# A twelve-block fp32 network on one core: stage seams overlapped, four banks for the first projections, experts copied on chip

**Profile.** One profiled execution on the slowest core, in us unless ns is written; L12 is line 12 of the kernel. 1 busy time (PEld: TensorE's weight loads), 2 busy tenths in 40 slices (PEclk: granted clock), 3 DMA queues, 4 the chain that ended last, 5 costly groups with the idle time before them and its releaser, 6 DMA issues.

```text
span 2105.7 us, 36738 instructions
## 1 busy us (share of the span) xinstructions
PE 1726.3 (82%) x13696; PEld 902.9 (43%) x13696; DVE 1291.6 (61%) x2587; ACT 1169.0 (56%) x2722; POOL 611.3 (29%) x759
## 2 busy tenths in 40 slices
PE   5997889798898979889588885968999676899976
PEld 1555345533355425543244332323554352355435
DVE  4775478545776467745477267636878445678844
ACT  3565355543465536565256554554888635388862
POOL 2552155300544035410255103313332031333202
PEclk9999999999899989999679696986999988699997
DMA  4000000000000000000252000005443020544303
GB/s 174 17 17 7 0 16 17 12 0 1 16 12 17 1 11 17 17 1 0 45 99 50 1 1 0 0 18 110 89 97 74 2 80 8 111 97 94 76 2 100
DMA packets 55272, 79.21 MB, mean 38 GB/s; under 512 B 6004, under 2 KB 38996, under 8 KB 54584
## 3 DMA queue, kind: packets, MB, share of 16 engines
q1 hardware_dynamic: 52536, 68.47, 14.8%
q0 software_dynamic: 2560, 8.39, 1.3%
HBM read 50.59 MB, written 16.88 MB: 32 GB/s over the span
## 4 chain that ended last, share of the span: by engine, by line
PE 58%; DVE 16%; ACT 13%; issue 7%; DMA 3%; POOL 3%; SPq 0%; DVEq 0%; POOLq 0%; ACTq 0%
PE ps L195 53%; ACT arena L583 4%; DVE arena L1331 2%; PE ps L476 2%; ACT arena L1310 2%; DVE arena L654 2%; ACT arena L260 1%; ACT arena L262 1%; DVE arena L697 1%; DVE arena L1078 1%; DMA arena<-scratch 1%; DMA arena<-arena 1%; PE ps L1226 1%; PE ps L568 1%; DVE arena L1340 1%
## 5 line engine op out<-in xcount | busy, mean ns | idle before, releaser
L195 PE MATMUL ps<-arena 32*64 32x128 f32 (+10 forms) x10192 | 720.8, 317 | 123.6 <-ACT arena L1310 27.5
L195 PEld LDWEIGHTS ps<-arena 128*18 128x18 f32 (+6 forms) x10192 | 409.0, 127 | 430.1 <-issue 118.9
L1331 DVE TENSOR_REDUCE arena<-ps 128x2 f32<-128x512 f32 x512 | 322.4, 685 | 108.9 <-PE ps L195 106.9
L1310 ACT ACTIVATE arena<-ps 128x512 f32<-128x512 f32 (+1 forms) x640 | 333.8, 575 | 78.8 <-PE ps L195 70.2
L195 PE MATMUL ps<-arena,w_L0f 128*128 128x512 f32 (+3 forms) x800 | 340.0, 555 | 36.1 <-ACT arena L303 14.5
L583 ACT ACTIVATE arena<-ps,arena 128x128 f32<-128x128 f32 x512 | 226.5, 460 | 132.1 <-DVE arena L699 132.1
L195 PE MATMUL ps<-arena,const 128*128 128x512 f32 (+1 forms) x528 | 187.5, 652 | 48.5 <-DVE arena L1759 21.8
L195 PEld LDWEIGHTS ps<-arena,w_L0f 128*128 128x128 f32 (+2 forms) x800 | 143.0, 195 | 170.8 <-issue 126.5
L779 POOL TENSOR_TENSOR arena<-arena 128x512 f32<-128x512 f32 x128 | 133.0, 1046 | 238.2 <-DVE arena L671 238.2
L654 DVE TENSOR_TENSOR arena<-ps,arena 128x1024 f32<-128x1024 f32 x128 | 153.2, 1205 | 22.9 <-PE ps L195 22.9
L594 ACT ACTIVATE arena<-ps 128x512 f32<-128x512 f32 x128 | 76.8, 600 | 127.5 <-DVE arena L654 124.7
(11 more groups left out here) (227 smaller groups left out, 2178.2 us busy)
## 6 DMA issues: line engine op xcount, KB each, us to landing
scratch<-arena SPq DMA_DIRECT2D x40, 384.0 KB, 2.8
arena<-scratch SPq DMA_DIRECT2D x80, 192.0 KB
arena<-scratch SPq DMA_DIRECT2D x80, 128.0 KB
arena<-arena SPq DMA_DIRECT2D x64, 128.0 KB, 2.3
arena<-scratch SPq DMA_DIRECT2D x80, 88.0 KB
w_L0f<-in_L0f SPq DMA_DIRECT2D x2, 1557.0 KB, 12.1
arena<-arena SPq DMA_DIRECT2D x80, 12.0 KB
const<-in_const SPq DMA_DIRECT2D x1, 1276.0 KB, 7.4
```

Of the source, the lines that this page charges most:

```text
L195: return self.nc.tensor.matmul(o, lhsT, rhs, start=start, stop=stop, skip_group_check=True)
L1310: S.activation(self.pt[g % 4][:, e, 0:both], ps[:, self.shifted_bank(2 * g + e), 0:both], ACT.Exp, scale=self.scale).then_inc(self.exped.s ...
L1331: o = V.tensor_reduce(mx, ps[:, self.score_bank(s), :].rearrange("p (t s) -> p t s", t=2), AXX, ALU.max)
```

**Starting point.**

| what | value |
|---|---|
| median of three runs | 2112.74 us |
| the profiled execution's own time | 2107.44 us |
| its span | 2105.7 us |
| mean granted TensorE clock, as a share of full speed | 0.904 |

**Computes.**

```python
x = x + 0.5 * L0_ffn(norm(x));  x = x + L0_attn(norm(x));  x = x + 0.5 * L0_ffn(norm(x))
x = x + 0.5 * L1_ffn(norm(x));  x = x + L1_attn(norm(x));  x = x + 0.5 * L1_ffn(norm(x))
x = x + 0.5 * L2_ffn(norm(x));  x = x + L2_attn(norm(x));  x = x + 0.5 * L2_ffn(norm(x))
x = x + 0.5 * L3_ffn(norm(x));  x = x + L3_attn(norm(x));  x = x + 0.5 * L3_ffn(norm(x))

# L0_ffn: two layers of
h = shift_token(x)                       # upper 64 features come from the token before
q, k, v = split(h @ wqkv)                # 8 heads of 64
q, k = rotary_xpos(l2norm(q) * qs, l2norm(k) * ks)
x = x + local_attention(q, k, v) @ wo    # windows of 64
h = layernorm(shift_token(x)) * lg + lb
a, g = split(h @ w1 + b1);  x = x + (a * gelu(g)) @ w2 + b2

# L3_ffn
n1 = _ln(x, ln1_g, ln1_b)                # 2 gated attentions of 16 heads, q/k/v of 8
x = x + einsum('bmtd,bm->btd', mha_out, softmax(mean(n1) @ mha_rw + mha_rb))
n2 = _ln(x, ln2_g, ln2_b)
topk_p, topk_i = top_k(softmax(mean(n2) @ ffn_rw + ffn_rb), 2)   # 2 of 8 experts for each of 8 sequences
x = x + sum_k(topk_p * (gelu(n2 @ fw1[topk_i]) @ fw2[topk_i]))
```

**Patch.** L0Norm makes the next stage's rotation tables and its first shift; the first L0Glu of each pair does the same for the second L0Attend. L0Attend's first eight blocks go through banks 0 to 3, with a fourth product buffer, and the first two value tiles move behind them. L1Attend and L3Attend project units 0 and 1 between the steps of the norm, L3Attend with its two norms interleaved. At the end of L1Attend and L3Attend, chunks 0 to 2 of the norm of a following Spike or L3Experts are made. L3Experts loads all eight experts on chip in place of the gather, and VectorE copies each chosen one to its tile, at a column read into a register.

```diff
 class L0Norm(Stage):
     def scalar(self, eng, ch):
...
+        n.wait_done(eng, 0)
+        self.attend.shift_low(eng, 0)
+        n.invert(eng, 3)
     def vector(self, eng, ch):
-        self.norm.vector(eng, ch)
+        n = self.norm
+        for x in range(4):
+            self.attend.make_table(x)
+        n.finish(eng, ch, 0)
+        n.wait_done(eng, 0)
+        self.attend.shift_high(eng, 0)
+        for c in range(1, NCHUNK):
+            n.finish(eng, ch, c)
 class L0Attend(Stage):
+    def block_bank(self, n):
+        return n % 4 if n < self.BLOCKS else 4 + (n // 2 + 1 + n % 2) % 2
+    def prod_at(self, n):
+        if n < self.BLOCKS:
+            return (self.prod + [self.spare])[n % 4], 2 * ((n - 4) // 2 + 1)
+        return self.prod[(n + 1) % 3], 2 * ((n - 3) // 2 + 1)
...
-        self.read(eng, n - (2 if second else 0))
-        self.wait_ge(eng, self.v_copied, z - 1 if second else z - 2)
+        if n < self.BLOCKS:
+            self.read(eng, n - 3)
+        else:
+            self.read(eng, n - (2 if second else 0))
+            self.wait_ge(eng, self.v_copied, z - 1 if second else z - 2)
 class L0Glu(Stage):
...
+                if u == 8 and self.attend is not None:
+                    self.attend.shift_low(eng, 0)
...
+            if 7 <= u < 11 and self.attend is not None:
+                self.attend.make_table(u - 7)
+            if u == 11 and self.attend is not None:
+                self.attend.shift_high(eng, 0)
 class SmallHeads(Stage):
+    NORM_CENTERS, NORM_MEANS, NORM_INVERTS, NORM_FINISHES = (4, 6, 12), (8, 10, 14), (9, 11, 15), (10, 12, 16)
...
     def heads_tensor(self, eng):
+            c = self.norm_at(s, self.NORM_CENTERS)
+            if c is not None:
+                n = self.next.norm
+                self.wait_ge(eng, self.topped, HEADS * U)
+                self.wait_ge(eng, self.added, PER * (c + 1))
+                self.wait_ge(eng, n.done, c - 1)
+                n.center(c)
 class L1Attend(SmallHeads):
     def tensor(self, eng, ch):
-        self.norm.tensor(eng)
+        n.center(0)
+        n.center(1)
+        n.mean(eng, 0)
+        n.center(2)
+        n.mean(eng, 1)
+        n.center(3)
...
+        self.project(eng, 0)
+        n.mean(eng, 2)
+        n.mean(eng, 3)
+        self.project(eng, 1)
 class L3Attend(SmallHeads):
     def scalar(self, eng, ch):
-        self.first.scalar(eng)
-        self.norm.scalar(eng)
+        f.square(eng, 0)
+        f.square(eng, 1)
+        f.invert(eng, 0)
+        f.square(eng, 2)
+        f.invert(eng, 1)
+        n.square(eng, 0)
+        f.square(eng, 3)
+        n.invert(eng, 0)
+        f.invert(eng, 2)
+        n.square(eng, 1)
+        f.invert(eng, 3)
+        self.bias(eng, 0)
...
 class L3Experts(Stage):
     def tensor(self, eng, ch):
-        self.norm.tensor(eng)
+        self.norm.center(3)
+        self.norm.mean(eng, 3)
...
-    def gpsimd(self, eng, ch):
-        G = self.k.nc.gpsimd
-        self.wait_ge(eng, self.rows_ready, 1)
-        for n in range(TOP_K * BATCH):
-            b, x = n // TOP_K, n % TOP_K
-            rows = self.row_no[:, x * BATCH + b:x * BATCH + b + 1]
-            eng.indirect_dma_start(self.chosen[n], None, self.k.ins["experts"], bass.IndirectOffsetOnAxis(ap=rows, axis=0)).then_inc(self.arrived[n].sem, 16)
+    def pick_expert(self, eng, n):
+        i = n % TOP_K * BATCH + n // TOP_K
+        at = eng.value_load(self.row_no[0:1, i:i + 1], min_val=0, max_val=(EXPERTS - 1) * EXPERT_N)
+        self.k.nc.vector.tensor_copy(self.chosen[n], self.experts[:, bass.ds(at, EXPERT_N)]).then_inc(self.picked.sem, 1)
+
+    def sync(self, eng):
+        for e in range(EXPERTS):
+            eng.dma_start(self.experts[:, e * EXPERT_N:(e + 1) * EXPERT_N], self.k.ins["experts"][e * P:(e + 1) * P]).then_inc(self.arrived.sem, 16)
```

More of the change, by code:

```diff
@@ L198 @@
 class Stage:
+    takes_norm = ahead = False
     def __init__(self, k, name):
@@ L226, in sync, with follow, __init__ @@
         pass
+    def follow(self, stage):
+        pass
 class Norm(Stage):
-    def __init__(self, k, src, dst, eps, sq, sd, scale=None, shift=None):
+    def __init__(self, k, src, dst, eps, sq, sd, scale=None, shift=None, centers=(0, 2, 4, 6), means=(1, 3, 5, 7), tag="norm"):
         super().__init__(k, "norm")
+        self.tag = tag
+        self.centers, self.means = centers, means
         self.src, self.dst, self.eps, self.sq, self.sd, self.scale, self.shift = src, dst, eps, sq, sd, scale, shift
@@ L515, in tensor @@
                 self.glu.norm.mean(eng, 0)
+            if G == -1:
+                for v in range(2):
+                    self.value(eng, v)
             if c is not None:
@@ L681, in vector @@
         k, ps, V, l = self.k, self.k.ps, self.k.nc.vector, self.l
[L682 to L690, removed]
         for G in self.steps():
             c = self.normed_at(G)
+            if G == -1:
+                for v in range(2):
+                    self.value_copy(eng, v)
             if self.live(G):
@@ L1004 @@
 class Spike(Stage):
+    takes_norm = True
     def __init__(self, k):
@@ L1020, in tensor @@
         k, ps, mm = self.k, self.k.ps, self.k.mm
-        self.norm.tensor(eng)
+        if self.ahead:
+            self.norm.center(3)
+        else:
+            self.norm.tensor(eng)
         if self.r == 0:
@@ L1024, in tensor @@
         for c in range(NCHUNK):
-            self.norm.wait_done(eng, max(c, 1))
+            self.norm.wait_done(eng, max(c, 0 if self.ahead else 1))
             for j in range(4):
@@ L1028, in tensor @@
                 mm(ps[:, j, :], k.wp("L1f", "fcT")[:, j * P:(j + 1) * P], self.h[:, chunk(c)]).then_inc(self.up.sem, 1)
+            if self.ahead and c == 0:
+                self.norm.mean(eng, 3)
             if c >= 2:
@@ L1051, in scalar @@
         k, ps, S = self.k, self.k.ps, self.k.nc.scalar
-        self.norm.scalar(eng)
+        if self.ahead:
+            self.norm.square(eng, 3)
+        else:
+            self.norm.scalar(eng)
         for c in range(NCHUNK):
+            if self.ahead and c == 1:
+                self.norm.invert(eng, 3)
             self.wait_ge(eng, self.down, c - 1)
@@ L1065, in vector @@
         k, V = self.k, self.k.nc.vector
-        self.norm.vector(eng, ch)
+        if not self.ahead:
+            self.norm.vector(eng, ch)
         for c in range(NCHUNK):
+            if self.ahead and c == 1:
+                self.norm.finish(eng, ch, 3)
             cs = chunk(c)
@@ L1085, in vector, with normed_ahead @@
         self.add(eng, NCHUNK - 1)
+    def normed_ahead(self, eng, ch):
+        pass
     def add(self, eng, c):
@@ L1160, in quad_at, with norm_at, follow @@
         return w if s % 4 == 0 and 0 <= w < self.QUADS * self.units else None
+    def norm_at(self, s, steps):
+        t = s - HEADS * self.units
+        return steps.index(t) if self.next is not None and t in steps else None
+    def follow(self, stage):
+        if stage.takes_norm:
+            self.next, stage.ahead = stage, True
+            stage.norm.centers, stage.norm.means = (0, 1, 0, 6), (5, 5, 5, 7)
     def score_bank(self, s):
@@ L1176, in wait_out, with project, bias @@
         self.wait_ge(eng, self.added, (u + 1) // self.members)
+    def project(self, eng, u):
+        k, ms, bs = self.k, self.member(u), self.tokens(u)
+        self.wait_ge(eng, self.biased, u)
+        self.last_norm.wait_done(eng, 3 if u >= 2 else 0)
+        for y, name in enumerate(("wq", "wk")):
+            o = k.mm(k.ps[:, 7, y * SEQ:(y + 1) * SEQ], k.wp(self.group, name)[:, ms], self.h[:, bs])
+        o.then_inc(self.projected.sem, 1)
+    def bias(self, eng, u):
+        k = self.k
+        self.wait_ge(eng, self.projected, u + 1)
+        self.wait_ge(eng, self.low, u - 1)
+        for y, name in enumerate("qk"):
+            o = k.nc.scalar.activation(self.qk[u % 2][:, y, :], k.ps[:, 7, y * SEQ:(y + 1) * SEQ], ACT.Identity, bias=k.C(f"{name}{self.tag}_{u % self.members}"))
+        o.then_inc(self.biased.sem, 1)
     def heads_tensor(self, eng):
@@ L1188, in heads_tensor @@
                 self.wait_out(eng, k - 4)
-                if u == 1:
+                if u == 2:
                     self.wait_prepared(eng)
[L1191 to L1194, removed]
+                self.project(eng, u)
             u = k - 1
@@ L1272, in heads_tensor @@
                 o.then_inc(self.weighed.sem, 1)
+            c = self.norm_at(s, self.NORM_CENTERS)
[5 more added lines that the diff above has]
+                n.center(c)
+            c = self.norm_at(s, self.NORM_MEANS)
+            if c is not None:
+                n = self.next.norm
+                self.wait_ge(eng, n.logged, c)
+                n.mean(eng, c)
     def heads_scalar(self, eng):
@@ L1279, in heads_scalar @@
             u = k + 2
[L1280 to L1285, removed]
+            if i == 0 and self.is_unit(u) and u >= 2:
+                self.bias(eng, u)
             u = k - 1
@@ L1316, in heads_scalar @@
```

(99 more changed lines are left out.)

109 lines of the change are left out of this document (73 added, 36 removed).

**Estimate beforehand.** The prediction took the kernel around the seams to be bound by latency, one engine's short step waiting for another's, not by an engine's load. Its terms, 36 + 18 + 4 + 8 + 6 - 13 = 59 us, gave 2054 us, range 2028 to 2082.

**After the run.** The edit saved 3.4% of the run time.

The changed kernel took 2039.03 us, the median of four runs (2031.31 to 2048.45). Before, it was 2110.88 us over the four runs that were compared. The ratio is 0.9661 with a 95% interval of 0.9608 to 0.9715: 71.9 us faster.

The account below looks back on a forecast made before the run.

Parts of the forecast that it names:

- L0 attention: Start of the four L0 attention stages: tables and first shift ahead save about 2 us, four banks 7 more; 36 us.
- the earlier start: L0 attention's first projection: tables and first shift made ahead save about 2 us in each of four stages.
- Early first units: First q/k projection needs chunk 0 alone, norms interleaved: L3 attention 9 us sooner, twice, 18 us; L1 attention 4 us.
- Norm chunks made ahead: Tails ahead of one Spike and two expert stages: 6 to 7 us saved, 4 charged; net about 8 over three stages.
- Experts: Expert stages: quicker start gains 6 us; register reads and copies on VectorE lose 13 us over 32 experts.
- The first term: Expert stages: index to first matmul, 4.6 us, shrinks by 3, twice, 6 us gained.
- The second, a slower loop: Expert loop: a 1 us register read makes VectorE the limit by 0.4 us; 13 us lost over 32 experts.

**Why the prediction was right in direction and range, and where its terms missed.**

The forecast was 2054 us, 59 us faster, within 2028 to 2082 us; the kernel took 2039.03 us, 71.9 us faster. The main cause of the gain is the L0 part, that is, rotation tables and first shift made one stage earlier, four PSUM banks for the first eight projections and one table load less in each L0Glu: with it alone the kernel took 2074.3 us against 2115.5, 41 us of the 72.

**L0 attention, 36 us forecast.** The forecast had four banks save 7 us and the earlier start 2 us in each of four stages. The mechanism was right: VectorE's rotations of 1.2 us set the pace once four banks hold the blocks. The four stages gained 34.7 us. With the banks alone undone they took 723.3 us against 701.3, and the kernel 18 us more (2057.1 us). So the banks are 22 us in these traces (17 to 23 by others with the same L0Attend) and the earlier start 12.7, where the forecast had 28 and 8. The earlier start was mis-sized because TensorE saved 3.03 - 0.89 = 2.1 us of idling and then ran its first matmuls faster too, the first four passes in 1.98 us instead of 3.75. The granted clock from first projection to norm sums rose from 0.77 before to 0.90 with the earlier start alone (and to 1.00 with the four banks), as these two stretches of the second L0Attend show (length, busy us of PE, PEld, DVE, ACT and POOL, clock, DMA share, GB/s):

```profile
246.47:266.27 19.80, 13.73 (x21) 4.20 (x21) 12.23 (x15) 4.83 (x9) 8.08 (x7) 0.77 0.06 13
241.57:258.93 17.36, 11.55 (x21) 3.45 (x21) 11.52 (x12) 6.08 (x10) 8.07 (x7) 0.90 0.07 15
```

That is the way of the clock gate in the Trainium skill, "TensorE: Matmul & The Clock Gate", section "What's actually happening": activity releases the throttle. Here the traces agree.

**Early first units, 18 us for L3 attention and 4 for L1 forecast.** The forecast let the first projection of L3 attention start as soon as chunk 0 of both norms is done, 9 us sooner. It came 6.1 us sooner in both stages, and the first row maxima 5.0 and 5.1 us sooner. The two stages without the norm in their tail took 542.8 us against 556.4 before: 13.6 us, not 18. What the forecast left out is TensorE's own order. In the second stage chunk 0 was done at 1708.49, but the projection stands behind the second norm's centering of chunk 2, for which TensorE waited 1.69 us, and one mean; it started at 1711.02, 2.5 us later. ScalarE's bias then waited for the projection:

```profile
1709.20 1.13 PE L195 MATMUL ps<-stream,const 128*128 128x512 f32 x2 [1.69 <-DVE stream L276]
1712.09 0.84 ACT L1286 ACTIVATE arena<-ps,cols 128x256 f32<-128x256 f32 x2 [1.94 <-PE ps L195]
```

Where the chain between bias and maxima lost one more microsecond was not followed. L1's first maxima came 6.3 us sooner, more than the 4 forecast. With this part undone alone the kernel took 2060.8 us, 22 us more than the changed one, so this is the second piece of the gain.

**Norm chunks made ahead, +8 us forecast.** Here the cost, 4 us for each stage whose tail takes three chunks of the next norm, was mis-sized. In L3 attention the tail grew from 21.7 to 29.5 and 27.9 us, 6 to 8 us, for 5 us of added ScalarE work and 6 to 7 us of added TensorE work: the forecast counted on slack that wasn't there. The two expert stages got back 11.7 us and the two tails paid 13.9. With the expert norms put back home the kernel took 2035.0 us, 4 us less, which the intervals don't separate. In L1 attention the tail took 28.6 us against 28.9 before (30.0 to 30.9 in four other traces with the norm in it), and the Spike stage behind it 6.3 us less. The same work was nearly free there: with it the granted clock of the tail was 0.95, without it 0.52. ScalarE also had more room there, 12.4 us of work in 28.9 against 14.5 in 21.7 in L3's tail, and no run parts the two reasons. Yet with Spike's norm put back home the kernel took 2033.1 us, 6 us less and not more, so what this piece is worth in the time stays open.

**Experts, +6 and -13 us forecast.** The first term, a quicker start of the expert loop, held: index to first matmul went from 4.6 to 1.8 us. The second, a slower loop, was the step that failed. It took the register read as 1 us and VectorE as the new limit by 0.4 us for each of 32 experts. The trace shows reads of 0.30 us, 0.32 us of idling between copies of 0.43 us, and only the first time 1.12 us. The Trainium skill, "DMA: Bandwidth & Descriptors", section "Latency and other measured facts", gives about 0.6 us as the floor of a `tensor_load`; the `TENSOR_LOAD` rows here lie under it, with 0.30 us in the median and 0.55 the first time, and the measurement decides. VectorE's load for an expert is then about 0.43 + 0.32 + 0.49 and 0.42 for the additions, 1.66 us, under TensorE's 1.9 (1.73 from one Gelu to the next, once its clock is full), and the loop kept its 30.3 us. The 13 us charged for it are about the whole gap between forecast and time (2054 - 2039 = 15 us). That the other misses nearly cancel is luck: by the traces about 10 us of gains forecast too high stand against 12 us in L0Glu, L0Scan and the middle of L1Attend that the forecast didn't have. With the gather put back alone the kernel took 2052.8 us, 14 us more. Only 6 of these are the first step; the rest is longer loops (35.0 us the first), stretched by stops of 5 us and more that the kernel before didn't have with the same gather. Against before, the copies are worth the first step alone.

**What the forecast didn't have.** The four L0Glu stages took 3.7 us less. Before, ScalarE loaded one table for Ln and one for Exp at each Glu, 1.28 us each:

```profile
214.32 1.28 ACT L260 ACT_TABLE_LOAD   x1
...
216.32 1.28 ACT L262 ACT_TABLE_LOAD   x1
...
218.27 1.28 ACT L877 ACT_TABLE_LOAD   x1
```

The change asks by hand for the set that holds both, and one load of the three is gone. The Trainium skill, "ScalarE: Activation LUTs", section "What ACT_TABLE_LOAD costs", puts 1.28 us on the load and another 1.38 on a drain. The 1.28 us agree; the whole step here, from the end of the Gelu at 214.30 to the Ln at 215.62, took 1.3 us, so no drain shows.

L0Scan, whose code is untouched, took 42.4 us in all seven traces with the L0 part and 45.9 before. Its matmuls ran faster at both ends: the first four passes took 1.98 us at a granted clock of 1.00, before 3.35 at 0.58, and the last four 1.98 at 1.00, before 3.66 at 0.54. Why the clock was lower there before is open. L1Attend's middle part, untouched as well, took 103.9 us at a clock of 0.87 after and 109.0 at 0.81 before:

```profile
1046.90:1155.90 109.00, 88.37 (x976) 46.33 (x974) 79.95 (x527) 60.32 (x143) 60.95 (x109) 0.81 0.40 78
```
```profile
999.10:1103.00 103.90, 82.37 (x974) 43.57 (x974) 79.86 (x527) 59.88 (x142) 60.75 (x109) 0.87 0.41 82
```

That is 5 us of L1Attend's 11.8, and it is not the change's own. With only the expert norms put back, and so the same code in this stage, it ran at 0.81 again:

```profile
1001.00:1110.00 109.00, 89.05 (x986) 46.66 (x987) 79.98 (x527) 60.79 (x144) 61.21 (x109) 0.81 0.40 79
```

Between executions of one program the time moved by up to 19 us (the kernel before, 2102.72 to 2121.52; the changed one, 2031.31 to 2048.45), and a piece of 5 us can't be read from the times.

**What to carry to other kernels.**

Look at the first microseconds of a stage on their own: with two banks handed between three engines, a start of eight blocks took 19.8 us, 17.4 with tables and shift made ahead, and 11.8 with four banks as well, which the later part had left idle. Before work is moved into the tail of the stage ahead, look how busy the engines are there and at which clock TensorE runs: at a clock of 1.00, with ScalarE busy 14.5 of 21.7 us, the tail grew by 6 to 8 us, about all of what was added; at 0.52, with ScalarE busy 12.4 of 28.9 us, it grew by 2 us at most. Price a piece that no row shows by a bound both ways, and let neither side enter the sum as if it were measured.

**What the hardware showed that wasn't expected.**

- A register read on VectorE from on-chip memory took 0.30 us, half-hidden behind the copy before it: it left 0.32 us between two copies, and 1.12 us (0.84 in the second stage) at the first.
- Added matmuls can cost next to nothing. In L1Attend's tail TensorE did 192 matmuls in 28.6 us at a granted clock of 0.95, and 180 in 28.8 us at 0.52. In all traces with the norm in that tail the clock was 0.89 to 0.95 and the tail 28.6 to 30.9 us; in the three without, before included, 0.52 and 28.8 to 28.9 us.
- ScalarE stood for 5 to 7 us in the expert loops of both kernels that had the gather back in the changed program, in each of the four loops and each time ahead of the sixth of 16 Gelus, 4.3 to 7.3 us after its input was ready, while the gather was in flight; VectorE waited for it. The kernel before had the same gather and no such stop. The Trainium skill, "Runtime: NRT & Kernel Launch", section "Instruction fetch mechanics", says that engines fetch their program in blocks over a DMA queue of their own, mostly hidden. One packet of the instruction queue did travel in the stop that ended at 1652.37 us, but none in the other three, and a packet travelled during the gather of the kernel before as well. So a late fetch is not shown, no run isolated it, and the cause is open.
